# Sorted leaf trees: five leaf buffers, four row buffers, a gapless order of slots, and row fetches and result stores issued by ScalarE

### What is the reference?

```python
def _fff(x, node_w, node_b, w1, b1, w2, b2):          # DEPTH 4, 16 leaves, LEAF_W 64
    cur = jnp.zeros((N,), jnp.int32)
    for _ in range(DEPTH):
        score = jnp.einsum('nd,nd->n', xf, node_w[cur]) + node_b[cur]
        cur = 2 * cur + 1 + (score >= 0).astype(jnp.int32)
    sel = jax.nn.one_hot(cur - N_NODES, N_LEAVES)
    hidden = jax.nn.relu(jnp.einsum('nd,ldh->lnh', xf, w1) + b1[:, None, :]) * sel.T[:, :, None]
    return jnp.einsum('lnh,lho->no', hidden, w2) + sel @ b2
q, k, v = _fff(x, q_...), _fff(x, k_...), _fff(x, v_...)
attn = softmax(jnp.einsum('bqd,bkd->bqk', q, k) * scale)
return jnp.einsum('bqk,bkd->bqd', attn, v)
```

### What was edited?

Weights get five buffers (`LB`) and rows four (`RB`). The rounds begin at step 28 instead of 34 and take 12 steps a tree instead of 14, and every step up to S0 - 1 holds a dense unit. SyncE issues only the fetches of leaf weights. ScalarE issues the fetch of the rows of round i three steps ahead of their transposes, and the store of round i three steps after them.

```diff
+LB, RB = 5, 4
-    ALONE, SPAN = 34, XG + 2
-    K0, V0 = ALONE, ALONE + SPAN
-    S0 = V0 + SPAN
+    ALONE = 28
+    K0, V0 = ALONE, ALONE + XG
+    S0 = V0 + XG + 1
...
-        dense = list(range(self.ALONE))
-        dense += [self.K0 + n for n in range(self.SPAN) if n % 2 == 0]
-        dense += [self.V0 + n for n in range(self.SPAN) if n % 4 != 3]
+        dense = list(range(self.S0 - 1))
         dense += [self.S0 + n for n in range(NG * NCH - len(dense))]
...
-        leaf = [st.sb(f"leaf{v}", [P, GT, LEAFC]) for v in range(3)]
-        xs = [st.sb(f"xs{v}", [P, GT, P]) for v in range(3)]
+        leaf = [st.sb(f"leaf{v}", [P, GT, LEAFC]) for v in range(LB)]
+        xs = [st.sb(f"xs{v}", [P, GT, P]) for v in range(RB)]
...
         @blk.scalar
...
+            def rows(i):
+                n, j0 = i // XG, GT * (i % XG)
+                if j0 == 0:
+                    act.wait_ge(s_sent[n], 16 * T)
+                need(act, s["tr"], i - RB + 1)
+                act.dma_start(xs[i % RB][:], core.tx[n][P * j0:P * j0 + GT_P, :].rearrange("(t p) d -> p t d", p=P)).then_inc(s_rows[i % RB], 16)
+
+            def store(i):
+                n, j0 = i // XG, GT * (i % XG)
+                act.wait_ge(s["ys"], i + 1)
+                act.dma_start(core.ty[n][P * j0:P * j0 + GT_P, :].rearrange("(t p) d -> p t d", p=P), ys[i % 2][:]).then_inc(s_out[i % 2], 16)
...
                 i = at.sparse(n, 1)
                 if i is not None:
                     leaf_hidden(i)
+                i = at.sparse(n, 1 - RB)
+                if i is not None:
+                    rows(i)
+                i = at.sparse(n, 3)
+                if i is not None:
+                    store(i)
...
         @blk.sync
         def _(sp):
-            def load(i):
+            def weights(i):
                 n, j0 = i // XG, GT * (i % XG)
                 if j0 == 0:
                     sp.wait_ge(s["table"], n + 1)
-                need(sp, s["dn"], i - 2)
+                need(sp, s["dn"], i - LB + 1)
                 for j in range(GT):
                     of = sp.value_load(table[0:1, NJ * n + j0 + j:NJ * n + j0 + j + 1], min_val=0, max_val=NLEAF - 1)
...
-                if j0 == 0:
-                    sp.wait_ge(s_sent[n], 16 * T)
-                sp.dma_start(xs[i % 3][:], core.tx[n][P * j0:P * j0 + GT_P, :].rearrange("(t p) d -> p t d", p=P)).then_inc(s_rows[i % 3], 16)
-
-            def store(i):
...
-            for n in range(2):
-                for i in range(XG * n, XG * n + XG + 2):
-                    if i < XG * n + XG:
-                        load(i)
-                    if i >= XG * n + 2:
-                        store(i - 2)
+            for i in range(2 * XG):
+                weights(i)
```

More of the change, by code:

```diff
@@ L2094, in attention_trees @@
         s = {n: st.sem(n) for n in names}
-        s_leaf, s_rows = [st.sem(f"leaf_loaded{v}") for v in range(3)], [st.sem(f"rows_loaded{v}") for v in range(3)]
+        s_leaf, s_rows = [st.sem(f"leaf_loaded{v}") for v in range(LB)], [st.sem(f"rows_loaded{v}") for v in range(RB)]
         s_out = [st.sem(f"leaf_stored{u}") for u in range(2)]
@@ L2161, in rows_T @@
             def rows_T(i):
-                pe.wait_ge(s_rows[i % 3], 16 * (i // 3 + 1))
+                pe.wait_ge(s_rows[i % RB], 16 * (i // RB + 1))
                 if i == 0:
@@ L2166, in rows_T @@
                 for j in range(GT):
-                    ins = pe.transpose(pA[:, cols_of(j)], xs[i % 3][:, j, :], ident)
+                    ins = pe.transpose(pA[:, cols_of(j)], xs[i % RB][:, j, :], ident)
                 ins.then_inc(s["tr"], 1)
             def up(i):
-                pe.wait_ge(s_leaf[i % 3], 16 * GT * (i // 3 + 1))
+                pe.wait_ge(s_leaf[i % LB], 16 * GT * (i // LB + 1))
                 pe.wait_ge(s["xsT"], i + 1)
@@ L2174, in up @@
                 for j in range(GT):
-                    ins = pe.matmul(pU[0:LW, cols_of(j)], leaf[i % 3][:, j, 0:LW], xsT[i % 2][:, cols_of(j)], start=True, stop=True)
+                    ins = pe.matmul(pU[0:LW, cols_of(j)], leaf[i % LB][:, j, 0:LW], xsT[i % 2][:, cols_of(j)], start=True, stop=True)
                 ins.then_inc(s["up"], 1)
@@ L2183, in down @@
                 for j in range(GT):
-                    ins = pe.matmul(pD[:, cols_of(j)], hid[i % 2][:, cols_of(j)], leaf[i % 3][0:LW + 1, j, LW + 1:LEAFC], start=True, stop=True)
+                    ins = pe.matmul(pD[:, cols_of(j)], hid[i % 2][:, cols_of(j)], leaf[i % LB][0:LW + 1, j, LW + 1:LEAFC], start=True, stop=True)
                 ins.then_inc(s["dn"], 1)
@@ L2284, in leaf_hidden @@
                     ins = act.activation(hid[i % 2][0:LW, cols_of(j)], pU[0:LW, cols_of(j)], ACT.Relu,
-                                         bias=leaf[i % 3][0:LW, j, LW:LW + 1])
+                                         bias=leaf[i % LB][0:LW, j, LW:LW + 1])
                 ins.then_inc(s["hid"], 1)
@@ L2366, in load @@
                     sp.wait_ge(s["table"], n + 1)
-                need(sp, s["dn"], i - 2)
+                need(sp, s["dn"], i - LB + 1)
                 for j in range(GT):
                     of = sp.value_load(table[0:1, NJ * n + j0 + j:NJ * n + j0 + j + 1], min_val=0, max_val=NLEAF - 1)
-                    sp.dma_start(leaf[i % 3][:, j, :], core.A["leaves"][n, bass.ds(of, 1), :, :].rearrange("o p c -> p (o c)")).then_inc(s_leaf[i % 3], 16)
-                if j0 == 0:
-                    sp.wait_ge(s_sent[n], 16 * T)
-                sp.dma_start(xs[i % 3][:], core.tx[n][P * j0:P * j0 + GT_P, :].rearrange("(t p) d -> p t d", p=P)).then_inc(s_rows[i % 3], 16)
-            def store(i):
-                n, j0 = i // XG, GT * (i % XG)
-                sp.wait_ge(s["ys"], i + 1)
-                sp.dma_start(core.ty[n][P * j0:P * j0 + GT_P, :].rearrange("(t p) d -> p t d", p=P), ys[i % 2][:]).then_inc(s_out[i % 2], 16)
-            for n in range(2):
-                for i in range(XG * n, XG * n + XG + 2):
-                    if i < XG * n + XG:
-                        load(i)
-                    if i >= XG * n + 2:
-                        store(i - 2)
+                    sp.dma_start(leaf[i % LB][:, j, :], core.A["leaves"][n, bass.ds(of, 1), :, :].rearrange("o p c -> p (o c)")).then_inc(s_leaf[i % LB], 16)
+            for i in range(2 * XG):
+                weights(i)
         @blk.vector
```

### What did one profiled run look like?

One profiled execution on the slowest core, in us unless ns is written; L12 is line 12 of the kernel. 1 busy time (PEld: TensorE's weight loads), 2 busy tenths in 40 slices (PEclk: granted clock), 3 DMA queues, 4 the chain that ended last, 5 costly groups with the idle time before them and its releaser, 6 DMA issues. The chain is left out here.

```text
span 1630.4 us, 21584 instructions
## 1 busy us (share of the span) xinstructions
PE 1119.4 (69%) x6345; PEld 824.8 (51%) x6347; DVE 901.1 (55%) x3102; ACT 547.1 (34%) x1095; POOL 408.6 (25%) x467
## 2 busy tenths in 40 slices
PE   4788799999676542439268858954464459758862
PEld 2656598999544442127146555543343337525631
DVE  7677656666488866713477746421121115645768
ACT  3475344444322220113146513311011115436641
POOL 1343000000011000433754305720034005124411
PEclk9899799999855555659569958965565559968985
DMA  6342100000040203022243101222233222024301
GB/s 228 103 119 64 27 1 1 2 0 1 12 144 0 72 26 103 27 83 82 68 127 103 48 1 46 91 70 66 68 107 99 67 67 57 16 60 113 108 6 51
DMA packets 110301, 103.37 MB, mean 63 GB/s; under 512 B 11184, under 2 KB 89392, under 8 KB 109808
## 3 DMA queue, kind: packets, MB, share of 16 engines
q1 hardware_dynamic: 102768, 87.26, 18.9%
q0 software_dynamic: 7424, 14.83, 3.0%
HBM read 62.07 MB, written 40.37 MB: 63 GB/s over the span
## 5 line engine op out<-in xcount | busy, mean ns | idle before, releaser
L850 DVE TENSOR_REDUCE mha_nm<-mha_pS 128x16 f32<-128x1024 f32 x96 | 117.2, 1220 | 24.5 <-PE mha_pS L612 24.5
L790 POOL TENSOR_TENSOR mha_ks<-KS,w_ctx 104x1024 fp32r<-104x1024 f32 (+1 forms) x48 | 90.9, 1895 | 119.7 <-POOLq L100 79.0
L2167 PE MATMUL tree_pZ<-w_ctx,tree_xs 128*128 128x128 f32 x96 | 24.9, 409 | 134.9 <-DMA tree_xs<-leaf_rows 134.7
L2462 DVE COPY tree_xsT<-tree_pZ 128x512 f32<-128x512 f32 x24 | 16.6, 691 | 172.6 <-PE tree_pZ L2167 172.6
L2284 ACT ACTIVATE tree_hid<-tree_pZ,tree_leaf 64x128 f32<-64x128 f32 x96 | 27.0, 356 | 248.0 <-PE tree_pZ L2175 248.0
L1443 ACT ACTIVATE ffn_hid<-ffn_pH,w_ffn 128x512 f32<-128x512 f32 x128 | 85.4, 688 | 54.3 <-PE ffn_pH L1366 53.7
L733 ACT ACTIVATE XH<-mha_pST 128x1024 f32<-128x1024 f32 x96 | 97.8, 1019 | 10.9 <-PE mha_pST L633 10.8
L612 PE MATMUL mha_pS<-mha_ks,mha_qs 96*128 96x256 f32 (+1 forms) x384 | 80.8, 338 | 25.8 <-DVE mha_nm L850 18.9
L1379 PEld LDWEIGHTS ffn_pE<-W2R,ffn_hid 128*128 128x128 f32 x768 | 94.1, 193 | 4.3
L1379 PE MATMUL ffn_pE<-W2R,ffn_hid 128*128 128x128 f32 x768 | 94.6, 277 | 0.0
L1555 DVE SCALAR_TENSOR_TENSOR ffn_acc<-ffn_pE,ffn_wt,ffn_acc 128x128 f32<-128x128 f32 x192 | 54.0, 343 | 65.0 <-PE ffn_pE L1379 65.0
(11 more groups left out here) (519 smaller groups left out, 2981.8 us busy)
## 6 DMA issues: line engine op xcount, KB each, us to landing
mha_qs<-queries SPq DMA_DIRECT2D x72, 256.0 KB, 4.0
tree_leaf<-in_leaves_dram SPq DMA_DIRECT2D x96, 96.5 KB, 2.0
queries<-mha_qh SPq DMA_DIRECT2D x24, 256.0 KB, 2.1
queries<-mha_ql SPq DMA_DIRECT2D x24, 256.0 KB, 2.4
leaf_rows<-top_none SPq DMA_DIRECT2D x12, 512.0 KB, 6.7
tree_xs<-leaf_rows SPq DMA_DIRECT2D x24, 256.0 KB, 3.0
leaf_results<-tree_ys SPq DMA_DIRECT2D x24, 256.0 KB, 2.3
EW<-in_L_W_dram SPq DMA_DIRECT2D x32, 128.0 KB, 2.8
```

Of the source, the lines that this page charges most:

```text
L790: pool.tensor_tensor(ks[b % KB][0:K1, :, :, :], kb, hb, ALU.mult).then_inc(s["k"], 1)
L850: dve.tensor_reduce(nm[:, t, :], pS[:], AX.X, ALU.max, negate=True).then_inc(s["nm"], 1)
```

### What were the times without the change?

| what | value |
|---|---|
| time before, median of 2 | 1637.05 us (1636.76 to 1637.35) |
| profiled execution: its time, and its span | 1632.61 us, 1630.4 us |
| busy share of the span: PE, DVE, ACT, POOL | 69%, 55%, 34%, 25% |
| first transposes of sorted rows; first scores | 1062.0 us; 1352.6 us |
| granted clock of 1031 to 1062, 1062 to 1180, 1200 to 1290, 1290 to 1352 us | 1.00, 0.55, 0.61, 0.63 |
| moved from 1062 to 1352 us | 22.64 MB, 78 GB/s; the two data queues 25.1% and 3.4% of 16 engines |
| median issue to landing: leaf weights, sorted rows, results | 1.9, 2.9, 2.3 us |
| ScalarE, one dense ReLU; the four of one round | 0.60 us; 1.12 us |

### Did it help?

Change in run time: -12.3%.

The changed kernel takes 1436.47 us (median of 2; 1434.45 to 1438.48) against 1637.05 us: a ratio of 0.8775, interval 0.8721 to 0.8828, 200.6 us less. The two profiled executions took 1632.61 and 1438.48 us; their 194.1 us are what the traces can account for.

A forecast was written before the change was run, and what follows sets the result against it. With the 13.5 us SyncE-TensorE loop broken, TensorE's own work bounds the rounds: start 1050.4, 25 steps of 4.7 us (118), plus 8 for transfers, scores near 1176 instead of 1352.6; 176 less 4 saves 172, giving 1465 us (1450 to 1489).

The forecast's parts named there:

- That the loop is broken and TensorE's own work is left, at the full clock: Sorted rounds: fetches running ahead end the 13.5 us loop; TensorE never idles, its clock stays up, 4.7 us a step.
- That the rounds begin six steps earlier, at 1050.4 us: Start of the sorted rounds: six steps earlier, 1062 - 11.6 = 1050.4 us.
- 25 steps of 4.7 us, 118 us in all: Sorted rounds up to the scores: dense step 1.94 us plus three sorted parts 2.76 us; 25 such steps make 118 us.
- 8 us added for the transfers: Sorted rounds: 8 us added, as 0.9 MB in 4.7 us is 190 GB/s, with the K gather on top.
- 4 us lost in the attention, as V's gather starts later: Attention: last store moves a step into the scores, V's gather starts later; some 4 us lost, 172 of 176 remain.
- Fetching the weights takes SyncE about 4.3 us a round: SyncE's queue in the rounds: leaf weights fetched up to five rounds ahead, about 4.3 us a round.
- The strongest rival: Sorted rounds: in-order ScalarE, held by fetches and stores, keeps the 13.5 us loop, 338 us instead of 302; slower 0.01.

### Why was the prediction wrong?

1465 us was forecast, in a range of 1450 to 1489; 1436.5 us was measured. The direction and the mechanism held. What failed is the size of three terms of the sum: the length of the steps, the 8 us added for transfers and the 4 us for the attention. They left the forecast saving of 172 us 22 us short of the 194.1 us between the profiled executions. The medians are 200.6 us apart, 6.5 us more: the two executions of the kernel before took 1637.05 us in the median and its profiled one 1632.61, and in two later measurements it took 1632.98 and 1634.55 us, so the start value was a few us high.

The main cause of the measured 200.6 us is the order in which one queue, SyncE's, issued transfers. Each round stored the results of round i - 2, then fetched four sets of leaf weights and only then the next rows; so the rows left 4.9 us after the store before them and landed 2.9 us later. TensorE, which works in order, puts the transposes of round i ahead of the last product of round i - 2, and the store of round i - 2 waits for that product: it came 5.8 us after the rows had landed, 13.5 us after the store before it, and the fetches of round i + 1 stood behind it. So SyncE waited for TensorE's results and TensorE for SyncE's rows, in turn. In the kernel before, SyncE waited for results ahead of all 24 stores, 193.8 us in all, and TensorE was idle for 134.7 us, waiting for rows (a line of SyncE's waits: us in total, times, longest; and one of the profile's page, with the idle time last):

```profile
SPq L2378 <- DVE tree_ys L2467: 193.8, 24, 27.6
```
```profile
L2167 PE MATMUL tree_pZ<-w_ctx,tree_xs 128*128 128x128 f32 x96 | 24.9, 409 | 134.9 <-DMA tree_xs<-leaf_rows 134.7
```

With nothing but the order changed (rows first, weights a round behind, store four rounds behind; three buffers, one queue, old slots) the kernel took 1483.76 us against 1634.55: 150.8 us of the gain. Step by step, the forecast against the runs:

- **That the loop is broken and TensorE's own work is left, at the full clock**: right. TensorE was busy for 107.6 of the 107.9 us between the first transposes and the first scores, at a granted clock of 1.00 (0.59 before). With the slots of before and the same 614 matmuls, 126 us of idle and 56 us of busy time went away, the latter being the clock.
- **That the rounds begin six steps earlier, at 1050.4 us**: right, 1050.0.
- **25 steps of 4.7 us, 118 us in all**: mis-sized by 10 us; they took 107.9 us. The 4.7 us were a dense step of 1.94 us and 2.76 us for the three parts of a round. The 1.94 us held: a dense unit takes 1.88 us, and each eighth one 0.52 us more. The 2.76 us ran to the modelled end of the last matmul, but the next work starts before that: from the first transposes of a round to the first matmul behind it are 2.52 us. Matmuls are pipelined, and what counts in a sum of steps is start to next start; this made 6 us of the 10. Most of the rest lies at the ends: the first two steps, in which not all three parts of a round are there yet, took 2.3 and 3.5 us (starts of the transposes below), and the last of the 25 holds no dense unit, as dense units fill the steps up to S0 - 2 only.

```profile
1049.97 0.66 PE L2166 MATMUL tree_pZ<-w_ctx,tree_xs 128*128 128x128 f32 x4
...
1052.28 0.66 PE L2166 MATMUL tree_pZ<-w_ctx,tree_xs 128*128 128x128 f32 x4
...
1055.78 0.66 PE L2166 MATMUL tree_pZ<-w_ctx,tree_xs 128*128 128x128 f32 x4
...
1060.18 0.66 PE L2166 MATMUL tree_pZ<-w_ctx,tree_xs 128*128 128x128 f32 x4
```

- **8 us added for the transfers**: wrong. They moved 204 GB/s and kept the DMA engines 72% busy (80% from 1100 to 1150 us), and rows still landed in 3.1 us (median of the stretch; 2.9 before) with a lead of two to three steps. The stores took 3.6 us instead of 2.3, and TensorE waited for none of them (VectorE did once, for 1.6 us).
- **4 us lost in the attention, as V's gather starts later**: wrong. The gather did start 4.9 us after the first scores (1.8 before), but from first scores to the end passed 278.3 us instead of 277.8, so 0.5 us were lost.
- **Fetching the weights takes SyncE about 4.3 us a round**, less than the 4.7 us of a step: wrong in size, and nearly without effect, as five buffers covered it. The 4.3 us don't follow from the 4.88 us between store and rows' fetch that they were read from; less the 0.38 us of the store's issue, these leave 4.5. A group of four fetches is shown with 3.7 us, from the start of the first to the end of the last, and leaves out what the queue does ahead of the first. Single fetches start 1.11 us apart (4.45 us a round), and in the busy stretch 1.22 us on average, 4.9 us a round against TensorE's 4.40, or 4.47 with the longer eighth units. SyncE was therefore the slower of the two and lived on the reserve: the last fetch was issued at 1150.8 us, and the last round waited 0.3 us for its weights. With three buffers of each kind the wait is there all along: 1452.8 us, 16 us more.

The 10 and 8 us, 3.5 of the 4 us and the 0.4 us by which the rounds began earlier than forecast make up the 22.

Single fetches of weights on SyncE's queue in the changed kernel, in the timeline of narrow stretches (start, duration of the issue):

```profile
1096.53 0.34 SPq L2387 DMA_DIRECT2D tree_leaf<-in_leaves_dram  x1
...
1097.63 0.34 SPq L2387 DMA_DIRECT2D tree_leaf<-in_leaves_dram  x1
...
1098.75 0.34 SPq L2387 DMA_DIRECT2D tree_leaf<-in_leaves_dram  x1
```

The parts of the change, each taken alone or back: more buffers alone bring nothing that is clear of noise (1631.55 us against 1632.98), a gapless order of slots alone 4 us (1630.19 against 1634.55). With the queue's order mended they are worth something: buffers 16 us (1452.8 without the extra ones), the second queue 22 us (1458.27 with SyncE issuing everything), the slots 14 us by the medians and 7 us by the profiled executions (1450.83 and 1445.79 us with the old ones). These three are differences to 1436.47 us, the median of two executions measured apart from them, so good to a few us.

The strongest rival, ScalarE held by its in-order issues so that the loop went on through it (1673 us), did not come: the row fetches and stores took ScalarE's queue 0.37 and 0.52 us each and lay inside its ReLUs, whose four took 1.11 us with them and 1.12 us without.

### What carries over to other kernels?

When an engine waits each round for a transfer, look at what stands ahead of that transfer's issue on its queue before adding buffers: a store that the waiting engine's own work releases, placed ahead of the next fetch, closes a loop that no buffer opens. Put fetches first and stores some rounds behind. More buffers, which alone had brought nothing here, paid after that (a second queue was tried on top of the new order only). What was left then was the issuing engine's own time for a round against the step of the engine that computes: a second queue shortens it, and buffers fetched ahead cover the difference. In sums of steps count from start to next start, on the queue (what it does ahead of an issue belongs to it) as on TensorE (the modelled end of a matmul does not).

### What did the runs show of the hardware?

- A transfer whose address comes from a register is dear to issue: 1.11 us from one to the next, of which the row of the issue shows 0.34; from a rows' fetch, whose address is fixed, to the issue behind it on SyncE's queue pass 0.48 us (1118.30 to 1118.78 us in the run with one queue). The rest of the 1.11 us is a load of the register, 262 ns at the least and 272 as the median (up to 1043 ns in the busy stretch; median 269 and at most 531 in the kernel before), some 0.25 us of steps on the register, and as much that no row fills. The Trainium skill, "DMA: Bandwidth & Descriptors", section "Latency and other measured facts", has a floor of about 600 ns for such a load (`tensor_load`); the loads in this trace are shorter, if what the trace shows is all of one.
- The rows of ScalarE's transfer issues lie over and between those of its activations, and the four activations take no longer with them (1.11 against 1.12 us).
- A share of idle time does not tell TensorE's clock by itself. A granted clock of 1.00 was kept in a kernel in which TensorE was idle for 13 us of 121 (three buffers of each kind), in waits of at most 1.9 us. With SyncE issuing everything it was idle for 12 us of 128.5, in waits of at most 2.1 us, and the clock fell to the lower level twice (0.93 on average); with the old slots it was idle for 9 us of 108 and the clock was 0.97. The first of the three as a stretch:

```profile
1050.50:1171.70 121.20, 108.48 (x656) 79.62 (x656) 51.84 (x77) 44.05 (x125) 48.57 (x49) 1.00 0.68 192
```
